# A two-layer gated transformer on one core: the last tile's attention output moved into the next stage, and setup's weight sums split between two engines

**Profile.** One profiled execution on the slowest core, in us unless ns is written; L12 is line 12 of the kernel. 1 busy time (PEld: TensorE's weight loads), 2 busy tenths in 40 slices (PEclk: granted clock), 3 DMA queues, 4 the chain that ended last, 5 costly groups with the idle time before them and its releaser, 6 DMA issues. The chain is left out here.

```text
span 910.5 us, 17687 instructions
## 1 busy us (share of the span) xinstructions
PE 793.5 (87%) x6401; PEld 584.7 (64%) x6416; DVE 721.3 (79%) x1418; ACT 591.4 (65%) x1149; POOL 109.1 (12%) x121
## 2 busy tenths in 40 slices
PE   0358999999999997599999868999999999859997
PEld 0246777677777666255555457777777787637876
DVE  6477688788888888689999788888788788855678
ACT  0886687878787779487888535666756756644420
POOL 5005422332233222000000010000000000000000
PEclk9959999999999998799999969999999999987999
DMA  8700000000000000410000070000000000000004
GB/s 308 274 1 24 13 16 22 12 12 23 12 12 12 12 1 2 119 24 1 0 0 0 1 143 19 12 24 13 12 23 12 12 23 1 1 1 1 1 4 181
DMA packets 20143, 31.45 MB, mean 35 GB/s; under 512 B 5184, under 2 KB 6336, under 8 KB 20096
## 3 DMA queue, kind: packets, MB, share of 16 engines
q1 hardware_dynamic: 19600, 30.76, 11.4%
q10 hardware_dynamic: 336, 0.07, 0.0%
q0 software_dynamic: 160, 0.00, 0.0%
HBM read 26.63 MB, written 4.19 MB: 34 GB/s over the span
## 5 line engine op out<-in xcount | busy, mean ns | idle before, releaser
L595 PE MATMUL a_pM<-a_KM,a_QD 128*128 128x192 f32 x512 | 113.8, 345 | 1.8 <-PEq L89 1.1
L781 DVE TENSOR_REDUCE a_nmax<-a_pM 128x8 fp32r<-128x384 f32 x128 | 69.4, 543 | 56.8 <-PE a_pM L597 56.6
L582 POOL TENSOR_TENSOR a_VM<-a_vT,ones 32x544 f32<-32x544 f32 x64 | 87.3, 1363 | 189.0 <-PE a_pY L620 125.1
L620 PEld LDWEIGHTS a_pY<-a_ET,a_VM 128*64 128x64 f32 x2176 | 73.4, 139 | 49.3 <-issue 46.0
L595 PEld LDWEIGHTS a_pM<-a_KM,a_QD 128*128 128x128 f32 x512 | 81.8, 189 | 15.6 <-issue 8.9
L671 ACT ACTIVATE a_E<-a_pM 128x384 f32<-128x384 f32 x128 | 63.0, 493 | 40.2 <-PE a_pM L604 39.3
L620 PE MATMUL a_pY<-a_ET,a_VM 128*64 128x48 f32 (+2 forms) x2176 | 86.4, 227 | 2.2 <-ACT a_yraw L696 2.2
L789 DVE STREAM_TRANSPOSE a_ET<-a_E 128x1024 f32<-128x1024 f32 x64 | 78.2, 1223 | 1.2 <-ACT a_E L671 1.2
L1218 PE MATMUL a_pX<-a_xT,a_wq 128*128 128x128 f32 x512 | 68.9, 290 | 0.9 <-DVE a_xT L1407 0.9
L1218 PEld LDWEIGHTS a_pX<-a_xT,a_wq 128*128 128x128 f32 x512 | 62.9, 200 | 5.3 <-DVE a_xT L1407 2.1
L1467 DVE TENSOR_REDUCE a_nmax<-a_pM 128x8 f32<-128x512 f32 x64 | 41.2, 686 | 28.7 <-PE a_pM L1222 28.7
(11 more groups left out here) (310 smaller groups left out, 1743.6 us busy)
## 6 DMA issues: line engine op xcount, KB each, us to landing
a_ctx<-in_ctx SPq DMA_DIRECT2D x32, 256.0 KB
x<-in_x SPq DMA_DIRECT2D x4, 1024.0 KB, 9.4
out<-x SPq DMA_DIRECT2D x16, 256.0 KB, 2.0
w_raw_down<-in_L_ffn_w_down SPq DMA_DIRECT2D x4, 688.0 KB, 14.6
w_raw_gate<-in_L_ffn_w_gate SPq DMA_DIRECT2D x1, 2560.0 KB, 18.9
w_raw_up<-in_L_ffn_w_up SPq DMA_DIRECT2D x1, 2560.0 KB, 17.5
f0w<-in_L_ffn_codes SPq DMA_DIRECT2D x4, 512.0 KB, 9.5
a_wq_in<-in_L_xattn_Wq SPq DMA_DIRECT2D x1, 1024.0 KB, 5.5
```

What stands on the lines that cost most here:

```text
L582: pool.tensor_tensor(VM[rows, a, :, :, 0, n, :], vT[rows, :, :, :], ones, ALU.mult).then_inc(spread, 1)
L595: pe.matmul(p[:, i, :, :], QD[:, a, t, :, :].rearrange("p n t -> p (n t)"), KM[:, a, :, TB * t:TB * t + W0], start=(i == 0), stop=False, s ...
L620: mm = pe.matmul(pY[a][r // 2][rows, lo:hi], VM[:, a, j, r, :, :, :].rearrange("p e n d -> p (e n d)"), ET[:, r, at:at + hi - lo], start=( ...
L781: dve.tensor_reduce(nmax[:, m, :], pM[m % NBM][:, :, :, :].rearrange("p i r c -> p (i r) c"), AX.X, ALU.max, negate=True).then_inc(maxed, 1)
```

**Timings so far.**

- time, median of 3 runs: 913.61 us (912.24 to 914.53)
- profiled execution: its own time: 912.26 us
- profiled execution: span of the trace: 910.5 us
- TensorE matmul busy: 793.5 us (87%)
- VectorE busy: 721.3 us (79%)
- ScalarE busy: 591.4 us (65%)
- GpSimd busy: 109.1 us (12%)
- mean granted TensorE clock: 0.951

**Task.**

```python
x = x + tanh(g_xattn[0]) * L0_xattn(layernorm(x), ctx_4096, ...)   # 8-head window attention
x = x + tanh(g_ffn[0])   * L0_ffn(layernorm(x), ...)               # ternary weights
x = x + tanh(g_xattn[1]) * L1_xattn(layernorm(x), ctx_4096, ...)   # grouped-query attention
x = x + tanh(g_ffn[1])   * L1_ffn(layernorm(x), ...)               # codebook weights

# L0_ffn, each of its three weights:
w_mean = mean(abs(w));  w_q = clip(round(w / (w_mean + 1e-5)), -1, 1)

# L1_xattn:
y = softmax(Q @ K.T * scale) @ V;  out = y @ Wo + bo

# L1_ffn:
dots = x2 @ cw.T          # 32 centroids, then normalised, softmax, threshold
qmask = any(soft > 0.5, axis=-1);  cmask = any(soft > 0.5, axis=0)   # over all rows
y = (x2 @ W.T + bias) * (qmask[:, None] & repeat(cmask, 16)[None, :])
```

**Patch.** The last tile's division, output projection and addition leave the second attention. Its iterations end one earlier on TensorE and ScalarE (`behind` 2 to 1) and on VectorE (3 to 2). What the last tile needs is kept in a class that outlives the stage. In the last stage's first pass VectorE takes the reciprocals in four parts at tiles 0 to 3 and the product at tile 3, ScalarE rounds at tile 4, VectorE splits at tile 5, TensorE takes the thirteen matmuls at tile 6, and VectorE adds and takes the statistics at tile 8. The norm of the first 15 tiles is finished at the start of the last stage; that of the last tile at tiles 10 and 11. One object holds the row norms of both uses. In setup the gate and up weights are loaded in two halves; ScalarE sums the first half and the short last rows, VectorE the second half.

```diff
@@ prepare @@
-            abs_sums(0)
+            abs_sums(0, (0, 2))
...
-            abs_sums(1)
+            abs_sums(1, (0, 2))
...
+            def second_half_sum(w):
+                rows, at, cols = parts[w][1]
+                dve.wait_ge(rw.loaded[w][1], 32)
+                dve.tensor_reduce(sums[0:rows, w, 1:2], raw[w][0:rows, at:at + cols], AX.X, ALU.add,
+                                  apply_absolute_value=True).then_inc(vector_summed, 1)
...
+            dve.wait_ge(constants, 1)
+            second_half_sum(0)
             make_ternary(0)
+            second_half_sum(1)
             make_ternary(1)
@@ FirstFfnRaw.load @@
-            sp.dma_start(dst[:, 0:FJ - 1, :], src[0:(FJ - 1) * P, :].rearrange("(j p) k -> p j k", p=P)).then_inc(self.loaded[w][0], 16)
-            sp.dma_start(dst[0:FR, FJ - 1, :], src[(FJ - 1) * P:FF, :]).then_inc(self.loaded[w][0], 16)
+            half = (FJ - 1) // 2
+            for n in range(2):
+                rows = slice(n * half, n * half + half)
+                sp.dma_start(dst[:, rows, :], src[n * half * P:(n + 1) * half * P, :].rearrange("(j p) k -> p j k", p=P)).then_inc(self.loaded[w][n], 16)
+            sp.dma_start(dst[0:FR, FJ - 1, :], src[(FJ - 1) * P:FF, :]).then_inc(self.loaded[w][1], 16)
@@ second_attention @@
-            over_tiles(pe, body, 0, 2)
+            over_tiles(pe, body, 0, 1)
...
-            over_tiles(act, body, 0, 2)
-            next_norms.root(act, sh, 0, EARLY_N)
+            over_tiles(act, body, 0, 1)
...
-                if isinstance(it, int) and it == N + 2:
-                    next_norms.finish(dve, sh, 0, EARLY_N, 0)
...
-                if live(-2):
+                if live(-2) and not last(it):
...
-                if isinstance(it, int) and it == N + 1:
+                if isinstance(it, int) and it == N - 1:
+                    dve.wait_ge(stat_ready, N - 4)
+                    norms.aggregate(dve, sh, 1, 0, N - 4)
+                if last(it):
                     dve.wait_ge(stat_ready, EARLY_N)
-                    next_norms.aggregate(dve, sh, 0, EARLY_N)
-            over_tiles(dve, body, 0, 3)
+                    norms.aggregate(dve, sh, 1, N - 4, EARLY_N)
+            over_tiles(dve, body, 0, 2)
@@ second_ffn, TensorE @@
+                if t == 6:
+                    pe.wait_ge(o_in.y_low, N)
+                    pe.matmul(pO[:, :], o_in.share[:, :], o_in.bo_parts[:, :], start=True, stop=False)
+                    for g in range(G):
+                        for y, w in ((o_in.yh, o_in.woh), (o_in.yh, o_in.wol), (o_in.yl, o_in.woh)):
+                            mm = pe.matmul(pO[:, :], y[:, g, :, :].rearrange("p b s -> p (b s)"), w[:, g, :],
+                                           start=False, stop=(g == G - 1 and y is o_in.yl))
+                    mm.then_inc(o_in.out_done, 1)
@@ second_ffn, ScalarE @@
-            norms.root(act, sh, EARLY_N, N)
+            norms.root(act, sh, 1, 0, EARLY_N)
...
+                if t == 4:
+                    act.wait_ge(o_in.normed, N)
+                    act.activation(o_in.yh[:, :, :, :], o_in.yT[:, :, :, :], ACT.Copy).then_inc(o_in.y_high, 1)
+                if t == TH + 2:
+                    norms.root(act, sh, 1, EARLY_N, N)
@@ second_ffn, VectorE @@
+            def invert_part(q):
+                rows = slice(q % 2, q % 2 + 1)
+                part = slice(2 * (q // 2), 2 * (q // 2) + 2)
+                dve.reciprocal(o_in.den[:, rows, part, :], o_in.den[:, rows, part, :]).then_inc(o_in.inverted, 1)
...
-            norms.aggregate(dve, sh, EARLY_N, N)
-            normalize(0)
-            normalize(1)
+            norms.finish(dve, sh, 1, 0, EARLY_N, 0)
             dve.wait_ge(cents_expanded, 1)
             dve.tensor_copy(cT[:, :, :], pCW).then_inc(cents_copied, 1)
+            normalize(0)
             low_part(0)
+            normalize(1)
             low_part(1)
...
+                if t < 4:
+                    invert_part(t)
                 if t == 3:
-                    norms.finish(dve, sh, EARLY_N, N, 1)
+                    dve.wait_ge(o_in.inverted, N - 1 + 4)
+                    dve.tensor_tensor(o_in.yT[:, :, :, :].rearrange("p g b s -> p b g s"), o_in.yraw[:, :, :, :],
+                                      o_in.den[:, :, :, :], ALU.mult).then_inc(o_in.normed, 1)
+                if t == 5:
+                    dve.wait_ge(o_in.y_high, N)
+                    dve.tensor_tensor(o_in.yl[:, :, :, :], o_in.yT[:, :, :, :], o_in.yh[:, :, :, :], ALU.subtract).then_inc(o_in.y_low, 1)
+                if t == 8:
+                    dve.wait_ge(o_in.out_done, N)
+                    dve.scalar_tensor_tensor(sh.x[:, N - 1, :], pO[:, :], sh.tanh_g[:, 2:3], sh.x[:, N - 1, :],
+                                             ALU.mult, ALU.add).then_inc(o_in.added, 1)
+                    dve.wait_ge(o_in.added, N)
+                    dve.bn_stats(sh.stats[:, N - 1, :], sh.x[:, N - 1, :]).then_inc(o_in.stat_ready, 1)
+                    dve.wait_ge(o_in.stat_ready, N)
+                    norms.aggregate(dve, sh, 1, EARLY_N, N)
+                if t == TH + 3:
+                    norms.finish(dve, sh, 1, EARLY_N, N, 1)
```

More of the change, by code:

```diff
@@ L69, in __init__ @@
         self.gate, self.up, self.down = sb("raw_gate", [P, FJ, D]), sb("raw_up", [P, FJ, D]), sb("raw_down", [P, KD, FF])
-        self.loaded = [[c.enter_context(nc.semaphore(f"w0_raw_loaded{w}_{k}")) for k in range(1 if w < 2 else KD)] for w in range(3)]
+        self.loaded = [[c.enter_context(nc.semaphore(f"w0_raw_loaded{w}_{k}")) for k in range(2 if w < 2 else KD)] for w in range(3)]
     def load(self, sp, io, w):
@@ L107, in prepare @@
         stat_ready, aggregated, std_ready, step = sem("stat_ready"), sem("aggregated"), sem("std_ready"), sem("vector_step")
-        abs_summed, totals, scaled, ternary = sem("abs_summed"), sem("totals"), sem("scaled"), sem("ternary")
+        abs_summed, vector_summed, totals, scaled, ternary = sem("abs_summed"), sem("vector_summed"), sem("totals"), sem("scaled"), sem("ternary")
         transposed, copied_act, copied_dve, gates = sem("transposed"), sem("copied_act"), sem("copied_dve"), sem("gates")
         block = c.enter_context(nc.Block())
-        whole = [(P, 0, (FJ - 1) * D), (FR, (FJ - 1) * D, D)]
-        summed = [whole, whole, [(P, o * FF, FF) for o in range(KD)]]
         HALF = (FJ - 1) // 2
         by_rows = [(P, 0, HALF * D), (P, HALF * D, HALF * D), (FR, (FJ - 1) * D, D)]
-        parts = [by_rows, by_rows, summed[2]]
+        parts = [by_rows, by_rows, [(P, o * FF, FF) for o in range(KD)]]
         first_part = [0, 3, 6, 10]
@@ L182, in _, with abs_sums @@
             n = 0
-            def abs_sums(w, ks=None):
+            def abs_sums(w, ks):
                 nonlocal n
-                for k, (rows, at, cols) in enumerate(summed[w]):
-                    if ks is None or k in ks:
-                        act.wait_ge(rw.loaded[w][k if w == 2 else 0], 16 if w == 2 else 32)
+                for k, (rows, at, cols) in enumerate(parts[w]):
+                    if k in ks:
+                        act.wait_ge(rw.loaded[w][k if w == 2 else min(k, 1)], 32 if w < 2 and k else 16)
                         if n:
@@ L231, in total @@
             def total(w):
-                pe.wait_ge(abs_summed, sum(len(p) for p in summed[:w + 1]))
+                pe.wait_ge(abs_summed, (2, 4, 8)[w])
+                if w < 2:
+                    pe.wait_ge(vector_summed, w + 1)
                 pe.matmul(pS[w][:, 12:16], sh.ones[:, :], sums[:, w, :], start=True, stop=True).then_inc(totals, 1)
@@ L421, with __init__ @@
 class RowNorms:
-    def __init__(self, nc, c, tag):
-        sb = lambda n, s, dt=F32: c.enter_context(nc.sbuf_tensor(tag + n, s, dt))
-        sem = lambda n: c.enter_context(nc.semaphore(tag + n))
+    def __init__(self, nc, c):
+        sb = lambda n, s, dt=F32: c.enter_context(nc.sbuf_tensor("n_" + n, s, dt))
+        sem = lambda n: c.enter_context(nc.semaphore("n_" + n))
         self.mv, self.std, self.t1, self.t2 = sb("mv", [P, N, 2]), sb("std", [P, N]), sb("t1", [P, N]), sb("t2", [P, N])
@@ L429, in __init__, with aggregate, root, finish @@
         self.steps = 0
-    def aggregate(self, dve, sh, lo, hi):
+    def aggregate(self, dve, sh, use, lo, hi):
         for t in range(lo, hi):
             dve.bn_aggr(self.mv[:, t, :], sh.stats[:, t, :]).then_inc(self.aggregated, 1)
-    def root(self, act, sh, lo, hi):
-        act.wait_ge(self.aggregated, hi)
+    def root(self, act, sh, use, lo, hi):
+        act.wait_ge(self.aggregated, N * use + hi)
         act.activation(self.std[:, lo:hi], self.mv[:, lo:hi, 1], ACT.Sqrt, bias=sh.eps[:, :]).then_inc(self.std_ready, 1)
-    def finish(self, dve, sh, lo, hi, n):
+    def finish(self, dve, sh, use, lo, hi, n):
         part = slice(lo, hi)
@@ L442, in finish @@
         st.n = self.steps
-        dve.wait_ge(self.aggregated, hi)
-        dve.wait_ge(self.std_ready, n + 1)
```

(67 more changed lines are left out.)

**Predicted.** Bound taken: two places where engines take turns with nothing beside them, so time removed there reaches the end. 913.6 - 4.5 (setup) - 5.4 (second attention's end) - 1.0 (clock) = 902.7 us, range 898 to 907.

**Outcome.** New time over old: 0.9871, so faster.

| | before | changed |
|---|---|---|
| time, median | 914.07 us (912.24 to 914.60, 4 runs) | 902.09 us (900.11 to 903.51, 4 runs) |
| ratio, with 95% interval | | 0.9871 (0.9845 to 0.9897) |
| profiled execution: its own time | 912.26 us | 901.13 us |
| profiled execution: span | 910.5 us | 899.4 us |
| mean granted TensorE clock | 0.951 | 0.959 |

What follows compares the result with a forecast made beforehand.

Steps and rivals of the forecast that it cites:

- setup: Gate and up weights' sums halved between ScalarE and VectorE: about 2.3 us saved at each, 4.5 us, rest of setup shifting whole.
- the tail: Second attention's end: a gap of about 11.3 us goes, 5.9 us are given back in the first pass, 5.4 gained.
- the clock: TensorE's clock of 0.56 over 834 to 840 us may ease with the shorter pause before it: 1 us on average.
- The gap at second attention's end: Last tile's reciprocal through statistics leave before the last stage's TensorE begins: about 11.3 us, twelve aggregations moved earlier costing near 0.5.
- The forecast's two rows: Kernel before: last tile's reciprocal starts at 806.70 us, the last stage's TensorE only at 818.79.
- The start of the last stage: Table load, root and norm steps, formerly hidden, delay the last stage's first transposes by 0.9 us.
- Up to the first product: VectorE's reciprocals (3.4 us) and product mostly hide behind expansion and the first product: net cost 0.5 us.
- The thirteen matmuls: First pass: thirteen matmuls at 0.24 us spacing enter a stretch where TensorE is always busy (840 to 850): cost 3.1 us.
- The last tile's norm at tiles 10 and 11: First pass of the last stage: the later root and norm steps cost 1.4 us.
- The strongest way to slower: TensorE held at 0.56 clock through first pass to 850 and beyond, VectorE's work exposed: some 14 us more, near 917; slower 0.03.

**Why the prediction was right.**

The change made the kernel 11.8 us faster (ratio 0.9871, 0.9845 to 0.9897); 902.7 us were forecast and 902.09 measured. The main cause is that two serial stretches were cut short. At the end of second attention, the 12.61 us between the start of the last denominator's copy and the last stage's first matmul shrank to 0.80, and about 6 us of that work came back within the last stage. In setup the gate and up weights are loaded in halves, ScalarE and VectorE each sum one, and the first attention's first matmul moved from 68.19 to 63.27 us. Each part was timed by itself: with setup's part alone the kernel took 4.8 us less (interval 2.9 to 6.8), with the moved output alone 6.7 us less (4.7 to 8.7), and the two ratios multiply to 0.9874, close to the 0.9871 of the whole change. Forecast were 4.5 for setup and 5.4 for the tail, with 1.0 more for the clock.

- Setup, forecast 2.3 us at the gate's total and as much at the up weight's. The gate's total came 2.45 us earlier. VectorE's half took 2.82 us where 2.7 were estimated. The up weight's total came 3.97 earlier in all, not 4.6 (twice 2.3), because VectorE's half starts only at 36.10, when the gate's ternary passes are done; ScalarE, freed of one half, was through with its parts 4.6 us earlier, and as it carries the rest of setup, the down weight's total came 4.58 earlier and the first attention 4.92. The step was right in size, but its reason at the gate was not the main one. The forecast credited the second engine. With the loads in halves and every sum left to ScalarE, the gate's total already came 2.02 us earlier: ScalarE starts on the first half at 19.85 us, when the second half is still under way. The second engine matters at the up weight, which lies ready: without it that total came at 42.00 us, with it at 39.45. Over the whole of setup the halved loads alone are worth 1.5 us at the first attention's start, the second engine the other 3.4.
- The gap at second attention's end, forecast as 11.3 us net of 0.5 for the aggregations moved ahead: measured 11.8 (12.61 to 0.80), and the tiles before it took 0.17 us longer. The forecast's two rows, the last reciprocal's start and the last stage's, are 12.09 us apart, which less 0.5 is 11.6; it gives no reason for the other 0.3.
- The start of the last stage, forecast 0.9 us: measured 1.5 (5.17 to 6.62 us from the first matmul to the first transposes). The table load of 1.28 us, the root and six norm steps had run in the shadow of the output projection; now the first normalised tile waits for them, from 801.59 to 804.60. The Trainium skill, page "ScalarE: Activation LUTs", section "What ACT_TABLE_LOAD costs", gives about 1283 ns for such a load; this trace agrees with 1.28 us. The same section of the Trainium skill adds a drain of about 1380 ns, which these rows do not show: the root starts at 802.88, 0.01 us behind the load. The 1.5 us hold against a start at full clock. Two kernels whose norm steps still run in the shadow, the one with setup's part alone and the one with only the query weights moved, took 6.66 and 6.53 us for the same stretch, since the first part of TensorE's expansion fell on a low clock there (granted 0.50 instead of 1.00). In the changed kernel that part ran at 0.50 too, but it is not what counts: the expansion's second part starts 4.49 us behind the first matmul, and 4.41 us in the kernel without reciprocals, whose first part ran at full clock. So the step costs 1.5 us over a start at full clock and nearly nothing over one at the low clock.
- Up to the first product, forecast 0.5 us: 0.9 (9.85 to 10.76). The four reciprocals, 3.8 us together, hide for the most part; without them this stretch took 10.31 us, with the clock not the same in the two. The kernel's median was 0.9 us lower, which two runs do not tell from nothing.
- The thirteen matmuls, forecast 3.1 us because TensorE is always busy there: they occupy 828.72 to 831.68, 2.96 us. Without twelve of them the stage was 3.4 us shorter up to its count, 2.7 of which are their own time and the rest the clock's on other matmuls.
- The last tile's norm at tiles 10 and 11, forecast 1.4 us: two of ScalarE's table loads lie on either side of these steps. The earlier one moves from 856.11 to 843.03 us, 13.08 ahead of the kernel before, the later one from 863.76 to 851.82, 11.94 ahead; so the steps cost 1.1.
- The clock, forecast as 1.0 us gained, since the pause before the stretch of 0.56 would be shorter: the term that was off. The first product did get shorter, 5.28 to 4.20 us on the chain of waits (the two lines below). But the later dips fell on other matmuls than before: one product on the chain that had run at full clock now ran at the low one, at 856 to 860 us, and the next one was spared. On the chain the four differences that go with a low clock (-1.05, +0.81, +1.64, -1.58) sum to -0.2 us.

The first product in the chain of waits, in the kernel before and then in the changed one:

```profile
834.04 5.28 PE f_bank L1621 x12
```

```profile
819.19 4.20 PE f_bank L1652 x12
```

Against the tail's 11.8 us stand 1.45 + 0.91 + 3.77 = 6.13 us given back from the last stage's first matmul to its count; the forecast had 5.9, or 4.9 with the clock's share. The 6.13 us are those of one profiled pair: among four kernels with the old last stage its length was 63.87 to 66.12 us, and against these the changed one's 71.08 is 5.0 to 7.2 us more. What the forecast missed is a shorter start of second attention, up to its first scores: 21.0 to 21.5 us in the four kernels with the moved output against 23.0 to 23.8 in the three with neither that nor the query weights moved. Moving only the sorted query weights into the old buffer gave 21.55 us, but no faster kernel (1.0005, 0.9988 to 1.0021), so this is no established part of the 11.8 us. In the profiled pair it is 1.8 us, of which the first layer, with the same code, took 1.15 back.

That the forecast and the median lie within 1 us is in part luck. The two steps and their prices were right in the main; but the clock gave 0.2 us and not 1.0, and what made up for it, about half a us more from the gap and about half a us from stretches that the forecast does not name (-1.80, +1.15 and +0.17), was not foreseen.

The strongest way to slower that the forecast named, TensorE at the low clock from the last stage's start through the whole first pass, did not come about: up to 846 us the low clock came twice, early in the stage and up to 822 us, and from there on TensorE was granted full speed, with VectorE's added work mostly beside it. The granted clock in the changed kernel, window by window (columns: stretch; its length; busy us, with the number of instructions, of TensorE's matmuls, its weight loads, VectorE, ScalarE and GpSimd; granted clock; DMA share; GB/s):

```profile
801.00:810.00 9.00, 7.32 (x40) 5.45 (x40) 3.94 (x15) 4.11 (x8) 0.00 (x0) 0.81 0.01 3
810.00:816.00 6.00, 4.72 (x32) 4.06 (x33) 6.00 (x11) 4.06 (x8) 0.00 (x0) 0.93 0.00 0
816.00:822.00 6.00, 5.87 (x21) 4.92 (x21) 5.00 (x11) 1.72 (x3) 0.00 (x0) 0.50 0.00 0
822.00:830.00 8.00, 8.00 (x48) 6.90 (x48) 3.60 (x8) 2.17 (x4) 0.00 (x0) 1.00 0.01 2
830.00:846.00 16.00, 15.02 (x101) 13.10 (x100) 9.73 (x23) 7.78 (x16) 0.00 (x0) 1.00 0.00 0
846.00:862.00 16.00, 13.22 (x66) 11.11 (x65) 10.74 (x35) 5.16 (x10) 0.00 (x0) 0.79 0.00 1
```

At 0.50, over 816 to 822 us, TensorE runs at 1.2 of its 2.4 GHz; the stretch of 0.56 in the kernel before lay at the same step, the first product, at 834 to 840 us.

**What to carry to other kernels.**

A pipeline's last step that runs alone at the end of a stage is worth its whole length; what it costs elsewhere is summed engine by engine: whole where that engine is always busy (3 us of TensorE here), in part where it often waits for others (here 0.9 us for a stretch that took in 3.8 us of VectorE's reciprocals), and with whatever it used to hide (a table load). Before a reduction over a load is shared with a second engine, try it on two halves of the load with one engine, and look at each total by itself. At the gate weight, still under way when the sum starts, the earlier start brought 2.02 of 2.45 us; at the up weight, which lay ready, only the second engine helped much, and over the whole of setup it brought 3.4 of 4.9 us. Judge changes of one or two us by the length of the stage concerned and take more than one execution: with the same code the first layer differed by up to 4.5 us between executions, and the last stage by 2.3.

**What the runs showed of the hardware.**

Loads landed at another time when a buffer that no DMA writes was moved: with the sorted query weights in the old weight buffer, the four broadcasts of the codes landed 8.9 us after their issue (median) instead of 9.5, and the second tile's context was waited for 0.68 us instead of 1.28. Over all eight kernels the broadcasts took 8.9 to 9.3 us with these weights moved and 9.4 to 9.5 without, the wait 0.28 to 0.68 and 1.00 to 1.39. These are single executions, and which accesses meet there is open.

VectorE's sum of magnitudes over 2,560 columns of SBUF took 2.82 us, and a scaling of as many columns 1.55. The Trainium skill, page "VectorE: DVE Perf Modes", section "The perf-mode tier table (the rule you actually need)", has `tensor_reduce` at the slowest rate only and `tensor_scalar` on fp32 at twice that; these two times, 1.8 to 1, agree.

The clock's dips move between executions of the same instructions. In the last stage's first part, with the same code, the granted clock was 1.00 in the kernel before and 0.50 with setup's part alone. The first layer, in the kernel before and then in the changed one without the output matmuls (columns as in the windows above):

```profile
68.20:527.10 458.90, 421.93 (x3985) 289.18 (x4001) 377.36 (x745) 350.66 (x607) 91.71 (x67) 0.97 0.06 16
```

```profile
63.20:526.00 462.80, 426.12 (x3985) 292.58 (x4001) 377.51 (x745) 350.17 (x607) 91.66 (x67) 0.96 0.07 16
```

VectorE and ScalarE are busy for the same time within half a us; the matmuls take 4.2 us more, and the stage is 3.9 us longer.
